# Triples of a recommendation tower: two row arrays of TensorE cut into four arrays of 64 rows and 64 columns

### Which function is being tuned?

```python
def _cin_layer(x_prev, x0, W, b):
    return jnp.einsum('bik,bjk,hij->bhk', x_prev, x0, W) + b[None, :, None]
x1 = _cin_layer(e, e, W1, b1)            # e: 2048 x 26 x 32, gathered from 26 tables
x2 = _cin_layer(x1, e, W2, b2)
z = jnp.sum(jnp.concatenate([x1, x2], axis=1), axis=-1)      # 2048 x 256
h = jnp.concatenate([z, dense_ctx], axis=1)                  # 2048 x 272
h = jnp.maximum(h @ W_top1 + b_top1, 0.0)
h = jnp.maximum(h @ W_top2 + b_top2, 0.0)
y = h @ W_top3
```

### What does the change do?

The weights of a group are split: the first 64 columns go to an array of 64 rows and 64 columns, the others (45 for n = 0, 33 for n = 1) to another one over the same rows that writes the partitions from 64 on. With two blocks of rows that makes four arrays. For n = 1 there were 96 weight columns; `prod` gets one more column of zeros at its end, so that the last array has 33 columns and not 32. The moving operand is read once for each array.

```diff
-PAIRS = ROWS[0] + ROWS[1]
+PAIRS = ROWS[0] + ROWS[1] + 1
+LAST_ROW = [ROWS[0], ROWS[1] + 1]
...
 SIDE = QUADS // 2
+ARRAY = P // SIDE
...
-                    last = nc.vector.memset(prod[h][:, :, at:at + 1], 1.0)
+                    nc.vector.memset(prod[h][:, :, at:at + 1], 1.0)
+                last = nc.vector.memset(prod[h][:, :, PAIRS - 1:PAIRS], 0.0)
             last.then_inc(s_prodc, 1)
...
-                    for u in range(QUADS // SIDE):
-                        rows = slice(u * SIDE * DIM, (u + 1) * SIDE * DIM)
-                        last = nc.tensor.matmul(
-                            ps_t[n][0:ROWS[n], u * SIDE:(u + 1) * SIDE, j * COLS:(j + 1) * COLS],
-                            prod[h][rows, r - h * HR, BASE[n]:BASE[n] + ROWS[n]],
-                            bd[p][rows, r, :, :], start=True, stop=True)
+                    for first, end in ((0, ARRAY), (ARRAY, LAST_ROW[n])):
+                        for u in range(QUADS // SIDE):
+                            rows = slice(u * ARRAY, (u + 1) * ARRAY)
+                            last = nc.tensor.matmul(
+                                ps_t[n][first:end, u * SIDE:(u + 1) * SIDE, j * COLS:(j + 1) * COLS],
+                                prod[h][rows, r - h * HR, BASE[n] + first:BASE[n] + end],
+                                bd[p][rows, r, :, :], start=True, stop=True)
                 last.then_inc(t_done[n], 1)
```

### What does the profiler show before the change?

How to read it: one execution, slowest core, us unless ns; L and a number is a source line. 1 busy time by engine, 2 the same in 40 slices (tenths; PEclk the granted TensorE clock), 3 DMA queues, 4 the chain that set the end, 5 groups by cost and what they waited for, 6 DMA issues and landing times.

```text
span 532.0 us, 16818 instructions
## 1 busy us (share of the span) xinstructions
PE 492.4 (93%) x6753; PEld 459.2 (86%) x6753; DVE 322.5 (61%) x1451; ACT 358.8 (67%) x889; POOL 320.2 (60%) x327
## 2 busy tenths in 40 slices
PE   2873977997999999999999999999999999999998
PEld 2553967787999999999999999999999999999987
DVE  5499479367766757575757575757585857554000
ACT  3663644754686868586868686777777786868642
POOL 6787887777777777777777777777777400000000
PEclk9985555697999999999999999999999999999999
DMA  8520000231011111101010101111111100000000
GB/s 269 159 55 13 12 12 12 64 82 34 15 20 31 20 33 18 35 17 35 16 36 15 37 15 32 21 22 28 22 31 19 29 6 5 8 3 6 4 6 3
DMA packets 29745, 17.29 MB, mean 33 GB/s; under 512 B 20278, under 2 KB 28646, under 8 KB 29667
## 3 DMA queue, kind: packets, MB, share of 16 engines
q1 hardware_dynamic: 18994, 9.77, 7.0%
q0 software_dynamic: 10240, 5.26, 6.5%
q10 hardware_dynamic: 432, 1.18, 0.7%
HBM read 14.77 MB, written 0.03 MB: 28 GB/s over the span
## 4 chain that ended last, share of the span: by engine, by line
PE 87%; DVE 4%; DMA 4%; ACT 3%; issue 1%; SPq 0%; DVEq 0%
PE ps_t L823 41%; PE ps_z L850 21%; PE ps_s L836 8%; PE ps L885 6%; DMA tt<-in_hot 4%; PE ps L875 3%; PE ps L876 3%; ACT bd L625 2%; PE ps L892 1%; PE ps_z L860 1%; PE ps L873 1%; DVE tt L430 1%; DVE hot_table L427 1%; PE ps_z L858 1%; DVE one_hot L506 1%
## 5 line engine op out<-in xcount | busy, mean ns | idle before, releaser
L374 POOL DMA_INDIRECT gathered<-in_tbl,idx_all x320 | 319.4, 998 | 99.7 <-issue 96.9
L625 ACT ACTIVATE tt<-ps_t 32x96 f32<-32x96 f32 (+4 forms) x588 | 231.9, 394 | 113.8 <-PE ps_t L823 103.5
L823 PE MATMUL ps_t<-bd,prod 64*109 64x54 f32 (+1 forms) x4096 | 223.7, 265 | 20.9 <-issue 12.1
L823 PEld LDWEIGHTS ps_t<-bd,prod 64*109 64x109 f32 (+1 forms) x4096 | 210.3, 179 | 34.5 <-issue 24.6
L850 PE MATMUL ps_z<-tt,cw 128*128 128x128 f32 x928 | 121.8, 281 | 0.7 <-ACT late L698 0.7
L850 PEld LDWEIGHTS ps_z<-tt,cw 128*128 128x128 f32 x928 | 109.5, 192 | 3.7 <-issue 1.1
L556 DVE TENSOR_TENSOR prod<-et,ps_e 128x16 f32<-128x16 f32 (+3 forms) x832 | 94.5, 193 | 0.0
L562 DVE TENSOR_TENSOR prod<-et,ps_e 128x256 f32<-128x256 f32 (+2 forms) x192 | 81.7, 480 | 1.1
L515 DVE TENSOR_REDUCE gathered<-ps_s 128x96 f32<-128x288 f32 x32 | 14.6, 457 | 102.6 <-PE ps_s L836 102.6
L625 ACT ACTIVATE bd<-et 32x864 f32<-32x864 f32 x64 | 60.2, 940 | 13.1 <-DVE et L527 11.7
L506 DVE TENSOR_SCALAR one_hot<-ids_b,row_no 125x768 bf16<-125x768 f16 x160 | 53.4, 406 | 0.0
(11 more groups left out here) (122 smaller groups left out, 236.4 us busy)
## 6 DMA issues: line engine op xcount, KB each, us to landing
gathered<-in_tbl,idx_all POOLq DMA_INDIRECT x320
ids_b<-hot_ids SPq DMA_DIRECT2D x16, 187.5 KB
late<-tt SPq DMA_DIRECT2D x144, 6.5 KB
w2t<-in_w2t SPq DMA_DIRECT2D x2, 832.0 KB, 16.6
late<-in_wt ACTq DMA_DIRECT2D x2, 512.0 KB
tt<-in_hot SPq DMA_DIRECT2D x1, 937.5 KB
gathered<-in_wa SPq DMA_DIRECT2D x1, 840.0 KB, 6.7
tt<-in_wb SPq DMA_DIRECT2D x1, 840.0 KB, 8.8
```

The source lines that it names most:

```text
L374: pool.indirect_dma_start(out=gathered[:, b, f * DIM:(f + 1) * DIM], out_offset=None, in_=tables[f], in_offset=bass.IndirectOffsetOnAxis(a ...
L625: return nc.scalar.activation(dst, src, ACT.Copy)
L823: last = nc.tensor.matmul(ps_t[n][0:ROWS[n], u * SIDE:(u + 1) * SIDE, j * COLS:(j + 1) * COLS], prod[h][rows, r - h * HR, BASE[n]:BASE[n] ...
```

### What were the times without the change?

| what | us |
|---|---|
| median of 3 runs | 533.48 |
| the profiled execution's own time / its span | 533.82 / 532.0 |
| PE, PEld busy | 492.4 (93%), 459.2 (86%) |
| ScalarE, VectorE, GpSimd busy | 358.8 (67%), 322.5 (61%), 320.2 (60%) |
| triples, PE busy (L823, x4096) | 223.7 |
| weights of the triples, PEld busy | 210.3 |
| share of L823 in the chain that ended last | 41% |
| one steady tile, 292.40 to 320.10 us | 27.70 |
| busy in it: PE, ScalarE, VectorE, GpSimd | 27.70, 20.64, 18.05, 20.99 |
| granted clock in it | 1.00 |

### What was expected?

TensorE was taken to bound the steady tiles, its triples steps paced by weight loads. From 533.5 us, 58 us saved over 14 steady tiles and 2 us added for GpSimd's gathers gave 477 us, range 467 to 520.

### Did it help?

Run time went down by 7.6%.

The changed kernel takes 493.45 us (median of 4 runs, 489.81 to 495.32) against 534.03 us before (4 runs, 532.18 to 535.03). The ratio is 0.9236, 95% interval 0.9172 to 0.9299: 40.6 us faster. The profiled execution took 489.81 us, with a span of 488.0 us against 532.0 before.

The account below looks back on a forecast made before the run.

Parts of the forecast that it names:

- the slower one: Triples groups: column arrays over the same rows load one after another, about 0.23 us more a group, 562 us; chance 0.28.
- The main cause: Triples groups: all four arrays load side by side, step 67 ns, group 1.07 us in place of 1.67 or 1.50.
- The slope: Triples steps: weights, not the 54 moving columns, set the pace, 0.82 ns a column and some 15 ns besides.
- A steady tile: The 14 steady tiles: 4.1 us less each, 58 us in all, a tile going from 27.7 to 23.6 us.
- ScalarE, counted as having room: Steady tiles: ScalarE's 20.6 us of work stays below the 23.6 us tile, so no term for it.
- Start-up: Tiles 0 and 1: they wait mostly for the weight folding, so no gain was counted there.
- GpSimd, named but not reached: Gathers: 1.31 us each, 20 in 26 us, so GpSimd's lead shrinks until about tile 15; 1 to 3 us allowed.

### Why was the prediction right, and where its steps missed?

I forecast 477 us, from 467 to 520 us, and faster at 0.67. Measured were 493.45 us against 534.03: inside the range and on the likelier side, but with 40.6 us gained where some 56 were expected. That range held the faster outcome alone; the slower one, at 562 us with a chance of 0.28, lay outside it. The total is also closer than its parts: too much gain in the steady tiles was partly made good by a gain in the start-up for which the sum had nothing.

**The main cause, right.** A group of the triples is 16 steps, and the prediction was that a step is paced by the widest array alone if all arrays load their weights side by side. The time fell because they do so, also two column arrays over the same rows: the step is set by 64 columns and no longer by 109 or 96. The group went from 1.67 and 1.50 us to 1.07 us, exactly the forecast from a line through the two widths before, 0.82 ns a column and 15 ns besides; and TensorE was busy with the triples for 161.0 us in place of 223.7. With both sets of weights sent to one column array, and as many records, the group took 1.83 us and the kernel 560.4 us. The Trainium skill, "TensorEngine Tiling (Array Packing)", Tiling Modes, states that different tiles can run weight loads and matmuls in parallel; by that rule, the trace agrees, with 1.07 us a group. The Trainium skill, "TensorE: Matmul & The Clock Gate", Part 3, The mechanism, says that a load overlaps running matmuls only if its rows differ; taken as a limit for column arrays over the same rows it would have given the slower kernel. This case's trace does not agree with such a limit: four arrays, two over each set of rows, took a step in 67 ns, and with one column array a pair of loads took 114 ns.

**The slope, right.** That weights and not moving columns set the pace held at 64 columns. The Trainium skill, "TensorE: Matmul & The Clock Gate", LDWEIGHTS (loading the stationary operand), gives columns / 1.2 as the time of a load, 0.83 ns a column; the two groups before differ by 0.82 ns a column. With the first array cut to 48 columns the step fell from 67 to 57 ns, where the line gives 54. The same 57 ns a record stood in the kernel with one column array, whether the second load had 45 columns or 33, so it may be a floor; no run shows what sets it.

**A steady tile, mis-sized.** I put it at 23.6 us. The pieces at their shortest add up to 23.79 us, but the mean tile took 25.69: 1.9 us is lost, so that 2.1 us a tile was won and not 4.1. The step that failed is the one that priced the doubled records by the arrays alone, and so put the time in which TensorE stands still inside a group at nothing. Almost all of the loss lies in the first 10 us of a tile, where the loads stop for up to 0.6 us and the matmuls for up to 0.4 us, with nothing in the profile that they wait for. It took two things at once. One is the 14 small transfers that copy rows of `tt` at that time: with them left out 0.02 us was lost there in place of 1.64, three tiles took 23.8 to 23.9 us each, and the kernel took 479.64 us; started 5 us later they took the stalls with them, and the time stayed at 492.84 us, as 0.96 us was then lost in the middle of a tile and 0.54 at its end. The other is dense records: the kernel before ran the same transfers with 32 records a group and lost nothing, with half of the groups put back to two arrays 1.14 us was lost, for 507.26 us; and with the 64 records in one column array, one every 29 ns in place of 17, 0.42 us was lost. ScalarE's last copy, which TensorE waits for at each tile's start, is not the cause of the stalls: moved earlier, it left 494.28 us and 1.85 us lost early.

**ScalarE, counted as having room.** The prediction set its 20.6 us of work beside a tile of 23.6 us and gave it no term. Over a whole tile there is room, but the work crowds into the second half: behind the fourth group it takes 12.1 us without idle time, and TensorE's own pieces there take 12.2 us at their shortest. After the change 26% of the chain that ended last runs through ScalarE, where it was 3%. With the first arrays cut to 48 columns the pieces at their shortest fell from 23.79 to 23.19 us a tile and the mean tile did not get shorter (25.77 us). How much of that is ScalarE's and how much the stalls', no run separates.

**What stays open.** That it is the fetch of instructions that the transfers hold up is inferred: both sequences stop, nothing is waited for, and TensorE now takes 16 KB of instructions 85 times and not 53, once for every 255 of its records. The Trainium skill, "Runtime: NRT & Kernel Launch", Instruction fetch mechanics, says that the sequencer fetches blocks of 16 KiB, 256 instructions, through a queue of its own while it runs the current ones, mostly hidden. The packets have that size here; the stalls do not line up with single fetches in the trace, and no run separated the fetch from the other things that these transfers could hold up, such as TensorE's reads.

**Start-up, missed the other way.** I counted nothing before tile 2, since tiles 0 and 1 seemed to wait for the weight folding. Tile 2 started 10.2 us earlier. The triples were on that path after all: up to tile 2 they kept TensorE busy for 40.1 us before and 21.9 us after. But a part of this is luck, as the granted clock differed: from 44 to 76 us it was 0.50 before, the lower level of 1.2 GHz throughout, and 0.76 after, a mean of both levels. The kernel with one column array, whose groups are slower than those before the change, had 0.82 there and also started tile 2 earlier, by 4.8 us. Why the clock differed stays open. The 10.2 us offset a part of the loss in the steady tiles; without them the time would be some 504 us, an estimate (493.45 + 10.2).

**GpSimd, named but not reached.** I allowed 1 to 3 us for its gathers, at 26 us a tile. In the steady part a gather comes every 1.25 us, 25 us a tile, still less than the 25.69 us that a tile took, and between 160 and 460 us nothing waits for them. They become the limit one step further on: without the small transfers VectorE waited 39.3 us for gathered rows and the tile stayed at 24.73 us.

### What carries over to other kernels?

When matmul time grows with the width of the weights and not with the moving columns, cut the weights into column arrays and expect the step of the widest one; here that held down to 48 columns, with 57 ns where the line gave 54. Where that doubles the instructions, look for stalls with no releaser in the densest stretch, and at which small transfers run there; a sum of pieces at their best time leaves them out. Before counting on the whole gain, work out the pace of the other engines too, by stage and not as a mean: here 23.8 us of TensorE a tile stood against 25 us of gathers, and ScalarE had 12.1 us of work beside TensorE's 12.2 in the second half of a tile.

### What did the hardware show that was not expected?

- Small transfers that TensorE doesn't wait for slowed it by 1.6 us a tile, once its records came every 17 ns (1.07 us / 64) in a burst. With one record every 29 ns 0.42 us a tile was lost beside the same transfers, and at 47 to 52 ns nothing.
- In one column array, records with 64 and with 45 or 33 columns of weights in turn took 57 ns each, for both widths; with four arrays and 48 columns the step was 57 ns too. That looks like the floor of one array with 54 moving columns in f32, but no run changed these columns.
